# Weights of the second and third stage converted to bf16 in DRAM, and loaded from there by SyncE's queue

### What is the reference?

```python
# x: (8, 4096, 1024) f32; core c of the kernel takes x[c]
def attn(x, Wq, Wk, Wv, Wg, gk_w1, gk_w2, gk_b2, g_norm_w, Wo):   # gated linear attention, 4 heads
    q = heads(x @ Wq, 256) * 256 ** -0.5
    k = heads(x @ Wk, 256)
    v = heads(x @ Wv, 512)
    gk = heads(log_sigmoid(x @ gk_w1 @ gk_w2 + gk_b2) / 16.0, 256)
    # per head, over time: S = S * exp(g_t)[:, None] + k_t[:, None] * v_t[None, :];  o_t = q_t @ S
    o = gla_scan(q, k, v, gk)
    g = x @ Wg
    o = o * rsqrt(mean(o * o, -1) + 1e-5) * g_norm_w * (g * sigmoid(g))
    return o @ Wo
def ffn(x, W_r, W_k, W_v, mu_r, mu_k):
    x_prev = x shifted by one step of time
    r = sigmoid((mu_r * x + (1 - mu_r) * x_prev) @ W_r.T)
    k = (mu_k * x + (1 - mu_k) * x_prev) @ W_k.T
    return r * (square(relu(k)) @ W_v.T)
x = layernorm(x + attn(x, ...))
x = layernorm(x + ffn(x, ...))
```

### What does the change do?

Five new DRAM tensors hold the weights of A2 and B as bf16. In the first five tiles of A1, GpSimd issues one converting transfer each, DRAM to DRAM, behind the load of the next tile's x. The weight loads of A2 and B read these tensors, and are issued by SyncE in place of GpSimd. The loads of x (f32) and of `orms` in A2 go to SyncE too; the loads of transposed x in A2 and of `ybuf` in B stay with GpSimd. Buffers and waits are otherwise as before.

```diff
--- before.py
+++ after.py
@@ -112,6 +112,11 @@
     murc_d = dt("murc", [128, 8], F32, kind="ExternalInput")
     mukc_d = dt("mukc", [128, 8], F32, kind="ExternalInput")
 
+    wgbf_d = dt("wgbf", [D, 2048], BF16)
+    wobf_d = dt("wobf", [2048, D], BF16)
+    wrtbf_d = dt("wrtbf", [D, D], BF16)
+    wktbf_d = dt("wktbf", [D, D], BF16)
+    wvtbf_d = dt("wvtbf", [D, D], BF16)
     if "A1" in phases:
         orms_d = dt("orms", [128, 16, L], BF16, **({} if "A2" in phases else {"kind": "ExternalOutput"}))
     else:
@@ -189,6 +194,7 @@
                 "gpsimd": s_gp, "sync": s_sy}
         S.sem = sems
 
+        bWBF = {}
         bARL = Buf("arenaL")
         bARH = Buf("arenaH")
         bGW2 = Buf("gw2")
@@ -249,6 +255,16 @@
             src_ap = src[:, :].rearrange("(kc p) f -> p kc f", p=128)
             return lambda E, d=dst, s=src_ap: E.dma_start(out=d, in_=s)
 
+        wconv_list = [("wg", wg_d, wgbf_d), ("wo", wo_d, wobf_d),
+                      ("wrt", wrt_d, wrtbf_d), ("wkt", wkt_d, wktbf_d),
+                      ("wvt", wvt_d, wvtbf_d)]
+
+        def emit_wconv(j):
+            name, src, dst = wconv_list[j]
+            bWBF[name] = Buf("bf_" + name)
+            S.group("gpsimd", [lambda E, s_=src, d_=dst: E.dma_start(
+                out=d_[:, :], in_=s_[:, :])], writes=[bWBF[name]], dma=True)
+
         def load_phase_a1_weights():
             S.group("gpsimd", [arena_load(A1_WQ, wq_d, 8, 1024)], writes=[bARL], dma=True)
             S.group("gpsimd", [arena_load(A1_WK, wk_d, 8, 1024)], writes=[bARL], dma=True)
@@ -271,6 +287,8 @@
             t0 = i * T
             if i + 1 < NT:
                 load_a1_x(i + 1)
+            if "A2" in phases and i < len(wconv_list):
+                emit_wconv(i)
             xfm = [B1t, B1u][i % 2]
             bXF = [bB1, bB1u][i % 2]
             fns = [lambda E, kc=kc, xfm=xfm: E.matmul(
@@ -481,13 +499,20 @@
 
         a2_obh = [[], []]
 
+        def arena_load_r(off, srcb, kc, ncols_per_kc, rbuf, wbuf):
+            dst = arena[:, off:off + kc * ncols_per_kc].rearrange(
+                "p (kc f) -> p kc f", kc=kc)
+            src_ap = srcb[:, :].rearrange("(kc p) f -> p kc f", p=128)
+            S.group("sync", [lambda E, d=dst, s_=src_ap: E.dma_start(out=d, in_=s_)],
+                    reads=[rbuf], writes=[wbuf], dma=True)
+
         def load_phase_a2_weights():
-            S.group("gpsimd", [arena_load(A2_WG, wg_d, 8, 2048)], writes=[bARL], dma=True)
-            S.group("gpsimd", [arena_load(A2_WO, wo_d, 16, 1024)], writes=[bARH], dma=True)
+            arena_load_r(A2_WG, wgbf_d, 8, 2048, bWBF["wg"], bARL)
+            arena_load_r(A2_WO, wobf_d, 16, 1024, bWBF["wo"], bARH)
 
         def load_a2(i):
             t0 = i * T
-            S.group("gpsimd", [lambda E, d=Xt[i % 2], t=t0: E.dma_start(
+            S.group("sync", [lambda E, d=Xt[i % 2], t=t0: E.dma_start(
                 out=d[:, :].rearrange("p (tc d) -> p tc d", tc=2),
                 in_=x_d[t:t + T, :].rearrange("(tc p) d -> p tc d", p=128))],
                 writes=[bX[i % 2]], dma=True)
@@ -495,7 +520,7 @@
                 out=d[:, :].rearrange("p (kc t) -> p kc t", kc=8),
                 in_=xt_d[:, t:t + T].rearrange("(kc p) t -> p kc t", p=128))],
                 writes=[[bB2, bB1][i % 2]], dma=True)
-            S.group("gpsimd", [lambda E, d=Ot[i % 2], t=t0: E.dma_start(
+            S.group("sync", [lambda E, d=Ot[i % 2], t=t0: E.dma_start(
                 out=d[:, :].rearrange("p (ch t) -> p ch t", ch=16),
                 in_=orms_d[:, :, t:t + T])],
                 writes=[bO[i % 2]] + a2_obh[i % 2], dma=True)
@@ -613,9 +638,9 @@
             S.group("vector", fns, reads=[srcb, bSTAT], writes=[dstb])
 
         def load_phase_b_weights():
-            S.group("gpsimd", [arena_load(B_WR, wrt_d, 8, 1024)], writes=[bARL], dma=True)
-            S.group("gpsimd", [arena_load(B_WK, wkt_d, 8, 1024)], writes=[bARL], dma=True)
-            S.group("gpsimd", [arena_load(B_WV, wvt_d, 8, 1024)], writes=[bARH], dma=True)
+            arena_load_r(B_WR, wrtbf_d, 8, 1024, bWBF["wrt"], bARL)
+            arena_load_r(B_WK, wktbf_d, 8, 1024, bWBF["wkt"], bARL)
+            arena_load_r(B_WV, wvtbf_d, 8, 1024, bWBF["wvt"], bARH)
 
         def load_b(i):
             t0 = i * T
@@ -750,11 +775,17 @@
             for i in range(NT):
                 emit_a1_tile(i)
         if "A2" in phases:
+            if "A1" not in phases:
+                for j in range(len(wconv_list)):
+                    emit_wconv(j)
             load_a2(0)
             load_phase_a2_weights()
             for i in range(NT):
                 emit_a2_tile(i)
         if "B" in phases:
+            for j in range(len(wconv_list)):
+                if wconv_list[j][0] not in bWBF:
+                    emit_wconv(j)
             load_b(0)
             load_phase_b_weights()
             b_front(0)
```

### What did one profiled run look like?

One profiled execution on the slowest core, in us unless ns is written; L12 is line 12 of the kernel. 1 busy time (PEld: TensorE's weight loads), 2 busy tenths in 40 slices (PEclk: granted clock), 3 DMA queues, 4 the chain that ended last, 5 costly groups with the idle time before them and its releaser, 6 DMA issues.

```text
span 2379.1 us, 30506 instructions; the slowest of 8 cores (2360.1 to 2379.1 us)
## 1 busy us (share of the span) xinstructions
PE 1777.0 (75%) x11264; PEld 1096.1 (46%) x11264; DVE 1222.5 (51%) x2739; ACT 465.0 (20%) x627; POOL 81.4 (3%) x97
## 2 busy tenths in 40 slices
PE   0477887777787777788745889889888577787775
PEld 0245544445554444554423555555555344444442
DVE  0145544454554444544431554544444577777786
ACT  0122222222222222222210101111111122222210
POOL 0000000000000000000000100000000000000000
PEclk9978888888988878988967999999999799989997
DMA  6411111011011011010038533433434512111210
GB/s 100 61 27 19 18 27 25 21 27 27 10 27 28 18 28 27 10 45 18 19 64 149 133 92 103 124 94 93 124 93 104 106 71 72 71 71 72 71 71 36
DMA packets 99635, 142.60 MB, mean 60 GB/s; under 512 B 4241, under 2 KB 69778, under 8 KB 99490
## 3 DMA queue, kind: packets, MB, share of 16 engines
q0 software_dynamic: 57184, 90.32, 18.8%
q1 hardware_dynamic: 42306, 50.35, 5.9%
HBM read 130.30 MB, written 50.33 MB: 76 GB/s over the span
## 4 chain that ended last, share of the span: by engine, by line
PE 50%; DVE 25%; DMA 9%; issue 9%; ACT 7%; DVEq 1%; ACTq 0%; POOLq 0%; SPq 0%
PE PO L549 7%; PE PBIG L297 6%; PE PBIG L518 5%; PE PBIG L330 5%; PE PO L346 5%; PE PBIG L700 4%; PE PO L453 3%; PE PO L688 3%; DVE F L312 3%; PE PBIG L435 2%; PE PO L460 2%; PE PBIG L402 2%; DVE B L706 1%; DVE V L304 1%; DVE F L725 1%
## 5 line engine op out<-in xcount | busy, mean ns | idle before, releaser
L518 PE MATMUL PBIG<-B,arena 128*128 128x256 bf16 x2048 | 260.4, 294 | 109.8 <-ACT F L525 70.2
L518 PEld LDWEIGHTS PBIG<-B,arena 128*128 128x128 bf16 x2048 | 215.2, 106 | 156.2 <-issue 114.3
L549 PE MATMUL PO<-arena,O 128*128 128x512 bf16 x1024 | 228.2, 381 | 19.3 <-DMA arena<-wo 11.3
L304 DVE CAST V<-PBIG 128x512 bf16<-128x512 f32 x128 | 86.6, 687 | 177.8 <-PE PBIG L297 174.5
L549 PEld LDWEIGHTS PO<-arena,O 128*128 128x128 bf16 x1024 | 99.5, 98 | 142.1 <-issue 29.4
L525 ACT ACTIVATE F<-PBIG 128x1024 f32<-128x1024 f32 x64 | 65.5, 1024 | 486.7 <-DVE Y L609 369.0
L529 DVE TENSOR_SCALAR V<-F,gnw_s 128x256 bf16<-128x256 f32 x256 | 73.8, 351 | 153.9 <-ACT F L525 153.8
L453 PE MATMUL PO<-B 128*128 128x256 bf16 x512 | 117.0, 317 | 41.8 <-DVE PM L429 41.5
L297 PE MATMUL PBIG<-arena,B 128*128 128x512 bf16 x512 | 131.2, 425 | 10.8 <-ACT F L288 10.8
L297 PE MATMUL PBIG<-arena,B1u 128*128 128x512 bf16 x512 | 131.6, 425 | 9.8 <-ACT F L288 9.8
L405 DVE COPY bcs<-PBIG 128x256 f32<-128x256 f32 x64 | 27.2, 425 | 186.5 <-PE PBIG L402 186.5
(11 more groups left out here) (121 smaller groups left out, 2751.3 us busy)
## 6 DMA issues: line engine op xcount, KB each, us to landing
orms<-O SPq DMA_DIRECT2D x16, 1024.0 KB
X<-x POOLq DMA_DIRECT2D x16, 1024.0 KB, 6.0
O<-orms POOLq DMA_DIRECT2D x16, 1024.0 KB, 6.5
ybuf<-Y SPq DMA_DIRECT2D x16, 1024.0 KB
Y<-ybuf POOLq DMA_DIRECT2D x16, 1024.0 KB, 5.6
out<-X SPq DMA_DIRECT2D x16, 1024.0 KB
B<-xt POOLq DMA_DIRECT2D x24, 512.0 KB, 6.8
arena<-wv POOLq DMA_DIRECT2D x1, 4096.0 KB, 28.3
```

The costliest lines, as they stand in the source:

```text
L304: S.group("vector", [lambda E, o=oap, b=bank: E.tensor_copy(o, PBIG[:, b * 512:(b + 1) * 512])], reads=[bPB[bank]], writes=[bV1q[tb * 2 + ...
L518: fns.append(lambda E, m=m, mm=mm, kc=kc, b0=b0, xfm=xfm: E.matmul(PBIG[:, b0 * 512 + mm * 256:b0 * 512 + (mm + 1) * 256], arena[:, A2_WG ...
L549: fns.append(lambda E, tb=tb, ng=ng, kc=kc, p=po: E.matmul(p[:, ng * 512:(ng + 1) * 512], ot[:, kc * 256 + tb * 128:kc * 256 + tb * 128 + ...
```

### What were the times without the change?

| | |
|---|---|
| time, median of 3 (lowest to highest) | 2380.19 us (2379.82 to 2383.04) |
| the profiled execution | 2380.62 us, span 2379.1 us |
| slowest and fastest core of it | 2379.1 and 2360.1 us |
| PE matmul, DVE, ACT, POOL busy | 1777.0, 1222.5, 465.0, 81.4 us |
| stage A1 ends, last DVE instruction | 1228.9 us |
| stage A2, first to last PE matmul | 1266.6 to 1839.8 us |
| stage B, first matmul with new weights | 1859.7 us |
| granted TensorE clock, mean of the core | 0.881 |

### What was expected?

TensorE was taken to bound the kernel, VectorE close behind. 15 us won at A1 to A2 less 9 lost at A2 to B made it 6 to 7 us faster: 2374 us, 8 times in 10 between 2363 and 2386.

### Did it help?

About level: a run takes 0.16% less time than it did.

| | before | after |
|---|---|---|
| time, median of 42 | 2382.67 us | 2379.07 us |
| ratio, 95% interval | 1 | 0.9984 (0.9979 to 0.9989) |
| profiled execution, its span | 2380.62, 2379.1 us | 2381.47, 2379.9 us |
| granted TensorE clock, slowest core | 0.881 | 0.876 |

A forecast was written before the change was run, and what follows sets the result against it.

The forecast's parts named there:

- win 15 us where A1 meets A2: A1 to A2: wo has landed by 1273, so the Wo matmuls start near 1279 in place of 1294.3.
- lose 9 net where A2 meets B: A2 to B: 12 us lost waiting for wkt, less about 3 us given back by the next tile's Y.
- the gate matmuls 8 us earlier: A1 to A2: wg lands near 1259 through SyncE, so the gate matmuls start 8 us earlier.
- the 4.8 us put down for each of the three 1 MB transfers ahead of wg: A1 to A2, SyncE's queue: orms store, X and O take 4.8 us each before wg's 14.
- the 4 us put down for the gating: A1 to A2: after 16.5 us of gate matmuls the gating needs about 4 more before the Wo matmuls.
- 12 us lost: A2 to B: weights wait behind the last ybuf store, so wkt lands near 1871.5 in place of 1859.7.
- Two loads of 2 MB were put down at 8 us each: A2 to B: the bf16 loads of wrt and wkt on SyncE take 8 us each, after a 4.8 us store.
- the part added to it: SyncE load cost: 2 us per transfer on top of 2.8 us per MB.
- forecast as 3 us: Stage B: the next tile's Y no longer stands behind three weights, giving back about 3 us.
- Inside A2 the forecast was nothing: Inside the stages no matmul waits for a transfer, so moving those loads gives nothing there.
- Conversion in A1 hides: A1: the conversions hide, as GpSimd is idle for most of a tile of some 75 us.
- The feared way to a slower kernel: A1: conversions take three times the weight loads, delaying x for five tiles; about 2400 us; slower had 0.17.

### Why was the prediction right, and where its terms were off?

The change was forecast to win 15 us where A1 meets A2, to lose 9 net where A2 meets B, and to end some 6 us faster, at 2374 us. It measured 3.8 us faster (interval 2.6 to 5.0), 2379.07 us, which lies inside the range given but among the outcomes within 0.2%, to which 0.33 was given, and not among the faster ones, which had 0.5. The main cause of this small result is that two large effects nearly cancel. From A1's end to A2's last matmul the changed kernel wins 18 us: 11.7 between the first gate and the first Wo matmul (28.5 to 16.8 us) and 6.1 over the rest of A2. Between A2's last layernorm and B's first weight matmul it loses 17.6 (9.7 to 27.3 us). The balance was forecast with the right signs at both joins, but that the sum came within 5 us is in part luck: the win at the first join was put 3 us too large and the loss at the second 5 to 6 too small, and a win of 6.1 us inside A2, forecast as nothing, made up for most of it.

**The loss is the place in the queue, not the load.** Before, GpSimd loaded B's weights (wr, wk, wv) while A2's last Wo matmuls ran, since the half of the SBUF tensor that holds wr and wk is free once the last gate matmul is done. The change put them on SyncE behind the last store of A2's output (ybuf), which cannot go before A2's last layernorm has ended. With the bf16 loads kept on SyncE and only wr and wk put ahead of that store, the ratio to the kernel before went from 0.9984 to 0.9902 (0.9885 to 0.9919), some 20 us, and the interval fell from 27.3 to 6.0 us; that is the place alone. With B's weight loads put back as they had been, converting and on GpSimd's queue, the ratio went from 0.9984 to 0.9932, 12 us.

**The first join: total nearly right, parts not.** The forecast had the gate matmuls 8 us earlier and the Wo matmuls 15. The gates did not move (36.1 to 35.9 us after A1's end), the Wo matmuls came 11.9 us earlier: wo lands 15.8 us after its issue in place of 27.8, by the time that the gates are done (two of the eight cores still wait 1.5 us). Two steps failed, in opposite directions.

The first is the 4.8 us put down for each of the three 1 MB transfers ahead of wg, taken from one ybuf store. The last store of the scan output (orms) took 8.0 us, the load of the same data (O) 6.8, and only the load of x 4.9 (medians, issue to landing). That is 5.3 of the missing 8 us, and wg with 14.7 us against 14 adds 0.7 (it took 26.7 when it was converted on the way); the remaining 2 come mostly from the row that the gain was counted from, the slowest core's, whose gates started 1.6 us later than the median. What the orms store costs can be told apart: with nothing beside it, inside A1, it takes 5.3 us, where a ybuf store alone takes 4.0 to 4.3; here a load of transposed x ran beside it on GpSimd's queue. So about 1 us goes with the form of the transfer (orms moves runs of 512 bytes, ybuf and x runs of 4 KB), and 2.7 with the neighbour.

The second is the 4 us put down for the gating between the gates and Wo. They do not stand there: the first 16 Wo matmuls need only the first half of the gated product and start right behind the gates; only the other 48 wait, 0.5 us. This gave back half of what the first step had missed.

**The second join was forecast at 12 us lost and lost 17.6.** Two loads of 2 MB were put down at 8 us each. They took 12.7 and 10.2 us, 7 more in all. Of these 7 us, 2 for each load are its own price: with nothing beside it a 2 MB bf16 load took 9.8 to 10.2 us, though the rate came out near the forecast (3.0 us per MB in the queue's line, 2.8 forecast); at that rate 2 MB are 6 us, so what was low is the part added to it, 4 us and not 2. The other 2.7 are a neighbour: the next tile's input Y, freed from its place behind the weights, now loads at the same time as wr. In the kernel with wr and wk ahead of the store this neighbour ran beside wv, and there wr took 10.0 us and wv 12.0, against 12.7 and 9.8. The store itself took 4.0 us and not 4.8.

What that same Y gives back was forecast as 3 us. From B's first weight matmul to the end of B's first tile the changed kernel takes 46.8 us in place of 51.2, so it gave back 4.4; the row of -2.8 to the end is this less what the later tiles of two executions differ by.

**Inside A2 the forecast was nothing, and 6.1 us were won.** It was argued that no matmul there waits for a transfer. That is true, but issuing one from GpSimd also costs VectorE time, on which the next gate matmuls wait. The layernorm's last step took 896 ns when GpSimd was issuing a load beside it and 807 ns otherwise, and 110 of 256 on the eight cores were so met; with the loads on SyncE none is. VectorE's idle time just before the step fell as well, from 0.22 to 0.11 us per tile. The gate matmuls' wait went from 4.63 to 4.44 us per tile, and back to 4.62 with the loads of tiles 1 to 15 put back on GpSimd; the tiles are 34.93 us apart in place of 35.27, and 35.13 with these loads put back. So of 0.34 us per tile 0.2 are this wait, and shown. The granted clock rose too, from 0.931 to 0.935, and whether that is a cause or follows from the shorter wait stays open.

**Conversion in A1 hides.** The five conversions take 12.5 to 39.2 us each in tiles of 71, and added alone to the kernel before they changed its time by nothing that shows (ratio 0.9991, interval 0.9971 to 1.0012). The feared way to a slower kernel, late x tiles in A1, did not come up. They are not without effect on their neighbours: the orms store that runs beside the conversion of wo took 17.6 us in place of 5.3 (medians), with no stretch of A1 that shows it.

### What carries over to other kernels?

When a load moves to another queue, read what stands ahead of it there and when that can go: a queue that issues one transfer at a time holds a weight load behind a store whose data come last. Then list which transfers that had stood in one line now run side by side, and take the price of each from a row with the same form and the same neighbour. A cheaper load is worth its own saving only if it is not issued later.

### What did the runs show of the hardware?

All of these are medians of eight cores, from issue to landing, with all eight cores loading at once. A converting load of 4 MB (bf16 side) from f32 took 26.7 us (wg) and 27.8 (wo), the same data as bf16 through SyncE's queue 14.7 and 15.8 us. 2 MB with nothing beside it took 14.4 to 14.9 against 9.8 to 10.2 us, and 12.0 to 12.7 as bf16 beside a 1 MB load of the other queue. A DRAM to DRAM conversion of 4 MB took 37.0 us (wg) and 37.7 (wo), longer than the same conversion into SBUF.

That issuing from GpSimd lengthens VectorE's instructions was not expected. The two lines show it in the kernel before (timeline; the first is two instructions):
```profile
1777.38 1.78 DVE L609 TENSOR_SCALAR Y<-F,statr 128x1024 f32<-128x1024 f32 x2 [0.18 <-DVE statr L604]
1777.40 1.27 POOL L494 DMA_DIRECT2D B<-xt  x1 [6.23 <-DMA X<-x]
```
The same two take 1.53 us with no GpSimd instruction beside them. The gating multiplies, also of one source, show both queues in the changed kernel's A2: 347 ns on average beside an issue of SyncE alone, 349 beside none, and 390 beside one of GpSimd. The Trainium skill, SBUF — State Buffer, "SBUF: two separate sides", says that VectorE in a two-port mode and GpSimd take one pair of ports by an exclusive lock, whichever comes first; and the Trainium skill, DMA: Bandwidth & Descriptors, "SWDGE vs HWDGE vs iDMA", that transfers issued by GpSimd have their descriptors written to SBUF by it, and those issued by SyncE do not. By these the lengthening belongs to GpSimd's issues alone. The traces agree as far as they go: SyncE's issues lengthen no gating multiply, and the single-source f32 step is longer beside an issue of GpSimd (896 against 807 ns on average), while the two-source multiply on the same data is not (1225 ns both ways). That the mechanism is the lock is not shown: the longest step took 1226 ns, 0.4 us more than usual, where an issue lasts 0.7 to 1.4 us.
